# Leaf rows of four fetched trees: summed on GpSimd before one turn by TensorE

## The chip, the cores and the metric

One core of one Trainium2 chip runs the whole program. The metric is device time in microseconds; the median of three runs of the kernel before is 2083.43 us (2078.61 to 2083.67).

## The reference

64 images are cut into 196 tokens each; a linear map embeds a token in 256 numbers, a gated attention layer follows, and then a layer of eight binary decision trees. The trees are what the change touches (B tokens, 8 trees, 255 nodes each):

```python
logits = x @ W_in.T + b_in
decisions = (logits > 0).astype(jnp.int32).reshape(B, PAR, N_NODES)
acts = jax.nn.silu(logits).reshape(B, PAR, N_NODES)
current = jnp.zeros((B, PAR), dtype=jnp.int32)
dmap = jax.nn.one_hot(current, N_NODES, dtype=acts.dtype)
for d in range(DEPTH):                       # DEPTH = 7
    moves = jnp.take_along_axis(decisions, current[..., None], axis=2)[..., 0]
    current = (current - cur_platform) * 2 + moves + next_platform
    dmap = dmap + jax.nn.one_hot(current, N_NODES, dtype=acts.dtype)
masked = acts * dmap
out = masked.reshape(B, WIDTH) @ W_out.T
h = h + out
```

A token's output is thus the sum, over the trees, of the W_out rows of the nodes that it visits, each scaled by silu of its logit.

## The kernel before

The images go in 32 units of two (392 tokens, held as 4 groups of 98). A software pipeline has one unit in its front part (embedding, attention) while the unit before it is in its trees, and each engine has a hand-written order of one body of the loop; semaphores join the engines. Trees 4 to 7 are dense: all 256 nodes go through TensorE. For trees 0 to 3 ("gathered") only the 127 inner nodes do; the leaf that a token reaches is found, and GpSimd fetches its row (its input weights, bias and output weights, 513 floats) by an indirect DMA, one for each tree and group of tokens, into one of 8 slots, which hold two trees. VectorE takes the dot product with the token's input, ScalarE applies silu and scales the output half of the row, and TensorE adds it, turned, to the accumulator out_acc by eight transposes for each tree. Their end (rows_added) frees the slots for the tree after next.

Of the kernel before, what the change touches and what calls it, by code (L numbers as in the profile page):

```python
# [24 lines left out]
ALU = mybir.AluOpType  # L25
ACT = mybir.ActivationFunctionType
# [6 lines left out]
P = 128  # L33
# [30 lines left out]
ROW_SLOTS = 8  # L64

# [50 lines left out]
def vit_tower(nc, x, cols, tok_w, uv_w, o_w, in_w, out_w, rel, rope, anc, ident_in, out):  # L116
    ctx = ExitStack()
    with ctx:
# [47 lines left out]
        leaf_rows = sb("leaf_rows", [P, ROW_SLOTS, ROW], F32)  # L166
        leaf_at = sb("leaf_at", [HALF, GATHERED, GROUPS], U32)
# [72 lines left out]
        rows_added, held_ok = sem("rows_added"), sem("held_ok")  # L240
# [195 lines left out]
        def _(pool):  # L436
# [24 lines left out]
            def fetch_rows(i, s, g, n=None):  # L461

                if i is None:
                    return
                if g == 0 and n is not None:
                    pool.wait_ge(v_ok, GROUPS * n + 1)
                if g == 0:
                    if first(i) and s == 0:
                        pool.wait_ge(table_ok, GATHERED * 16)
                    pool.wait_ge(leaf_at_ok, GATHERED * i + s + 1)  # L470
                    if GROUPS * (s + 1) > ROW_SLOTS or not first(i):
                        pool.wait_ge(rows_added, GATHERED * i + s + 1 - ROW_SLOTS // GROUPS)
                    if s > 0 or not first(i):
                        pool.wait_ge(held_ok, GATHERED * i + s)
                    pool.tensor_tensor(held[:, :], minus_half[:, 0:1], minus_half[:, 0:1], ALU.mult).then_inc(held_ok, 1)  # L475
                pool.indirect_dma_start(  # L476
                    row_slot(s, g), None, table,
                    bass.IndirectOffsetOnAxis(ap=leaf_at[:, s, g:g + 1], axis=0),
                    element_offset=s * P * ROW).then_inc(row_landed(i, s, g)[0], 16)

# [7 lines left out]
            def body(p, i, n, nx):  # L488
                late_splits(i, n, 0)
                late_splits(i, n, 1)  # L490
                fetch_rows(i, 0, 0)
                fetch_rows(i, 0, 2)
                fetch_rows(i, 0, 1)
                fetch_rows(i, 0, 3)
                late_splits(i, n, 2)
                fetch_rows(i, 1, 0, n)
                fetch_rows(i, 1, 2)
                fetch_rows(i, 1, 1)
                fetch_rows(i, 1, 3)
                late_splits(i, n, 3)  # L500
                fetch_rows(i, 2, 0)
                fetch_rows(i, 2, 1)
                fetch_rows(i, 2, 2)
                fetch_rows(i, 2, 3)
                late_splits(i, n, 4)
                fetch_rows(i, 3, 0)
# [3 lines left out]
                norm_roots(n, 1)  # L510
                norm_roots(nx, 0)
# [16 lines left out]
        def _(act):  # L528
# [184 lines left out]
            def scale_rows(i, s):  # L713

                if i is None:
                    return
                act.wait_ge(leaf_active, GATHERED * i + s + 1)
                for g in range(GROUPS):
                    w = row_slot(s, g)[:, ROW_IN:ROW]
                    act.activation(w, w, ACT.Copy, scale=leaf_act[:, s, g:g + 1]).then_inc(rows_scaled, 1)  # L720
# [11 lines left out]
            def body(p, i, n, nx):  # L732
                silu_tree(p, 7, 1)
                copy_h(n, 0)
                ffn_x_high(i, 0)
                ffn_x_high(i, 1)
                copy_h(n, 1)
                if first(n):
                    build_rows()
                silu_tree(p, 7, 0)  # L740
                scale_rows(p, 3)
                silu_tree(i, 0, 0)
                hid_high(p, 7)
# [5 lines left out]
                hid_high(i, 0)  # L749
                make_xn(n, 1)  # L750
                silu_tree(i, 2, 0)
                norm_apply(n, 0, 2)
                norm_apply(n, 0, 3)
                make_xn(n, 2)
                make_xn(n, 3)
                hid_high(i, 1)
                x_high(nx, 0)
                xn_high(n, 0)
                silu_tree(i, 3, 0)
                leaf_number(i, 1)  # L760
                xn_high(n, 1)
                leaf_number(i, 2)
                x_high(nx, 1)
                hid_high(i, 2)
                silu_base(n)
                silu_v(n, 0)
                scale_base(n, 1)
                leaf_silu(i, 0)
                scale_rows(i, 0)
                silu_v(n, 1)  # L770
                v_high(n, 0)
                v_high(n, 1)
                scale_base(n, 0)
                silu_tree(i, 4, 1)
                hid_high(i, 3)
                silu_v(n, 2)
                v_high(n, 2)
                silu_v(n, 3)
                qk_high(n, 0)
                qk_high(n, 1)  # L780
                silu_u(n, 0)
                leaf_number(i, 3)
                v_high(n, 3)
                silu_tree(i, 4, 0)
                silu_tree(i, 5, 1)
                silu_u(n, 1)
                leaf_silu(i, 1)
                scale_rows(i, 1)
                kern_high(n, 0)
                kern_high(n, 1)  # L790
                silu_u(n, 2)
                x_high(nx, 2)
                hid_high(i, 4)
                silu_u(n, 3)
                silu_tree(i, 5, 0)
                mix_high(n, 0)
                mix_high(n, 1)
                hid_high(i, 5)
                mix_high(n, 2)
                silu_tree(i, 6, 1)  # L800
# [5 lines left out]
                scale_rows(i, 2)  # L806
                x_high(nx, 4)
                hid_high(i, 6)
                leaf_silu(i, 3)
                x_high(nx, 5)  # L810
# [3 lines left out]
                norm_apply(n, 1, 3)  # L814

# [19 lines left out]
        def _(dve):  # L835
# [216 lines left out]
            def body(p, i, n, nx):  # L1052
# [3 lines left out]
                decisions(i, 0)  # L1056
                decisions(i, 1)
                mask(i, 0)
                hid_low(p, 7)
                decisions(i, 2)  # L1060
                mask(i, 1)
                if first(n):
                    build_toward()
                hid_low(i, 0)
                decisions(i, 3)
                mask(i, 2)
                final(p)
                hid_low(i, 1)
                xn_low(n, 0)
                xn_low(n, 1)  # L1070
                residual(n, 0)
                residual(n, 1)
                hid_low(i, 2)
                leaf_dots(i, 0)
                rotate_qk(n, 1)
                decisions(i, 4)
                mask(i, 3)
                v_low(n, 0)
                decisions(i, 5)
                v_low(n, 1)  # L1080
                rotate_qk(n, 0)
                v_low(n, 2)
                qk_low(n, 0)
                qk_low(n, 1)
                hid_low(i, 3)
                leaf_dots(i, 1)
                mask(i, 4)
                v_low(n, 3)
                add_rel_bias(n, 0)
                add_rel_bias(n, 1)  # L1090
                square_relu(n, 0)
                square_relu(n, 1)
                kern_low(n, 0)
                kern_low(n, 1)
                x_low(nx, 0)
                hid_low(i, 4)
                mask(i, 5)
                gate(n, 0)
                mix_low(n, 0)
                gate(n, 1)  # L1100
                decisions(i, 6)
# [4 lines left out]
                hid_low(i, 5)  # L1106
                mix_low(n, 3)
                x_low(nx, 1)
                leaf_dots(i, 2)
                x_low(nx, 2)  # L1110
                mask(i, 6)
                update_h(n, 0)
                update_h(n, 1)
                norm_stats(n, 1, 0)
# [5 lines left out]
                decisions(i, 7)  # L1120
# [20 lines left out]
        def _(pe):  # L1141
# [230 lines left out]
            def add_rows(i, s):  # L1372
# [3 lines left out]
                pe.wait_ge(rows_scaled, GROUPS * (GATHERED * i + s + 1))  # L1376
                for m in range(DC):
                    for g in range(GROUPS):
                        at = slice(ROW_IN + m * P, ROW_IN + (m + 1) * P)
                        last = pe.matmul(out_acc[:, m, g * HALF:(g + 1) * HALF], row_slot(s, g)[:, at],  # L1380
# [15 lines left out]
            def body(p, i, n, nx):  # L1396
                make_u(i, 0)
                tree_visits(p, 4)
                make_u(i, 1)
                tree_logits(p, 5, 1)  # L1400
                tree_out(p, 3, 0)
                tree_logits(p, 6, 0)
                scores(i, 0)
                scores(i, 1)
                tree_logits(p, 6, 1)
                add_rows(p, 1)
                tree_visits(p, 5)
                make_u(i, 2)
                make_u(i, 3)
                tree_out(p, 3, 1)  # L1410
                mix(i, 0)
                mix(i, 1)
                tree_out(p, 4, 0)
                mix(i, 2)
                mix(i, 3)
                tree_out(p, 4, 1)
                tree_visits(p, 6)
                project_o(i, 0, range(0, 3))
                project_o(i, 0, range(3, EC))
                project_o(i, 1, range(0, EC))  # L1420
                tree_logits(p, 7, 0)
                embed(n, 0)
                turn_h(i, 1, 0)
                turn_h(i, 1, 1)
                embed(n, 1)
                tree_logits(p, 7, 1)
                embed(n, 2)
                tree_out(p, 5, 0)
                embed(n, 3)
                embed(n, 4)  # L1430
                embed(n, 5)
                turn_ffn_x(i, 0)
                turn_ffn_x(i, 1)
                tree_out(p, 5, 1)
                tree_visits(p, 7)
                add_rows(p, 2)
                turn_h(n, 0, 0)
                turn_h(n, 0, 1)
                tree_out(p, 6, 0)
                tree_logits(i, 0, 0)  # L1440
                tree_logits(i, 1, 0)
                if first(n):
                    turn_rows()
                tree_visits(i, 0)
                tree_out(p, 6, 1)
                tree_logits(i, 2, 0)
                add_rows(p, 3)
                find_leaf(i, 0)
                tree_visits(i, 1)
                tree_out(p, 7, 0)  # L1450
                tree_visits(i, 2)
                tree_logits(i, 3, 0)
                find_leaf(i, 1)
                tree_out(p, 7, 1)
                tree_logits(i, 4, 0)
                turn_xn(n, 0)
                turn_xn(n, 1)
                find_leaf(i, 2)
                tree_out(i, 0, 0)
                tree_out(i, 0, 1)  # L1460
                tree_out(i, 1, 0)
                turn_normed(n, 0)
                tree_out(i, 1, 1)
                tree_visits(i, 3)
# [3 lines left out]
                tree_logits(i, 4, 1)  # L1468
                tree_out(i, 2, 0)
                make_v(n, 1)  # L1470
                make_v(n, 2)
                tree_logits(i, 5, 0)
                make_v(n, 3)
                tree_out(i, 2, 1)
                add_rows(i, 0)
                find_leaf(i, 3)
# [92 lines left out]
```

## Time and profile before

| | |
|---|---|
| median time of three runs | 2083.43 us |
| profiled execution: its own time / span in the trace | 2077.75 us / 2075.9 us |
| TensorE (PE) matmuls busy | 2034.1 us, 98% |
| weight loads (PEld) busy | 1918.2 us, 92% |
| VectorE (DVE) busy | 1626.5 us, 78% |
| ScalarE (ACT) busy | 1403.7 us, 68% |
| GpSimd (POOL) busy | 728.1 us, 35% |
| mean granted TensorE clock | 0.993 |
| DMA | 163.13 MB, mean 79 GB/s |

The span is the time from the first to the last instruction of the one execution that was traced. A busy time is the union of an engine's instructions, and matmuls overlap one another, so the durations of single matmuls add up to more than TensorE's time. L1380 and the like are lines of the kernel.

### The profile page before, as it was taken

What the parts mean: (1) busy time and instruction counts of PE and PEld (TensorE: products, weight loads), DVE (VectorE), ACT (ScalarE), POOL (GpSimd) and SP (SyncE); (2) the same over time, 40 slices, a digit from 0 to 9 for tenths busy, and PEclk for the clock granted to TensorE, in tenths of its full rate; (3) what the DMA queues carried; (4) which work ended last, traced back from release to release, by engine and by line L of the source; (5) the groups of instructions that cost most, each with busy time, mean ns of one, the idle gap of its engine ahead of it and who ended that gap; (6) DMA issues with size and microseconds to landing.
All of it is one profiled execution on the core that took longest, in us unless ns stands there. A gap on an engine that the chain in (4) does not pass through costs nothing. (4 is left out here: it accounts for less than half of the span.)

```text
span 2075.9 us, 42491 instructions
## 1 busy us (share of the span) xinstructions
PE 2034.1 (98%) x13256; PEld 1918.2 (92%) x13256; DVE 1626.5 (78%) x4210; ACT 1403.7 (68%) x3085; POOL 728.1 (35%) x905
## 2 busy tenths in 40 slices
PE   6899999999999999999999999999999999999997
PEld 5799999999999999999999999999999999999997
DVE  5678878787877888777878787878778887778785
ACT  5556677667676667776666776676766667666665
POOL 3553343233332333333323432333323333333333
PEclk8999999999999999999999999999999999999999
DMA  5222232223222223222222322232222232222222
GB/s 159 82 80 80 82 85 67 69 70 92 81 75 68 77 70 86 80 74 70 73 81 81 85 66 70 70 93 80 74 70 77 70 85 81 74 68 72 73 71 78
DMA packets 81999, 163.13 MB, mean 79 GB/s; under 512 B 17102, under 2 KB 48048, under 8 KB 81968
## 3 DMA queue, kind: packets, MB, share of 16 engines
q0 software_dynamic: 40960, 103.02, 18.7%
q1 hardware_dynamic: 41008, 59.71, 9.7%
q8 instruction: 17, 0.28, 0.1%
q14 instruction: 14, 0.11, 0.0%
HBM read 148.76 MB, written 13.90 MB: 78 GB/s over the span
## 5 line engine op out<-in xcount | busy, mean ns | idle before, releaser
L476 POOL DMA_INDIRECT leaf_rows<-leaf_table,leaf_at x512 | 528.8, 1033 | 186.2 <-issue 186.2
L453 POOL TENSOR_TENSOR inv_root<-to_root,minus_half 98x8 f32<-98x8 f32 x64 | 94.8, 1481 | 748.7 <-DVE to_root L877 428.2
L1144 PE MATMUL out_acc<-hid_hi,outw_lo 128*128 128x392 f32 x768 | 285.4, 372 | 0.3 <-issue 0.2
L1144 PE MATMUL hid_ps<-ffn_x,in_lo 128*128 128x392 f32 x768 | 268.1, 349 | 7.9 <-POOL in_lo L445 6.9
L1145 PE MATMUL hid_ps<-ffn_x,in_hi 128*128 128x392 f32 x768 | 262.3, 342 | 0.0
L1146 PE MATMUL out_acc<-hid_hi,outw_hi 128*128 128x392 f32 x768 | 262.3, 341 | 0.0
L1145 PE MATMUL out_acc<-hid_lo,outw_hi 128*128 128x392 f32 x768 | 261.8, 341 | 0.0
L1146 PE MATMUL hid_ps<-ffn_x,in_hi 128*128 128x392 f32 x768 | 260.8, 340 | 0.0
L685 ACT ACTIVATE hid<-hid_ps,col 128x392 f32<-128x392 f32 x256 | 150.8, 589 | 124.0 <-DVE decide L982 89.0
L837 DVE TENSOR_TENSOR hid_lo<-hid,hid_hi 128x392 fp32r<-128x392 f32 (+1 forms) x256 | 197.4, 771 | 39.5 <-ACT hid_hi L530 38.8
L720 ACT ACTIVATE leaf_rows<-leaf_rows,leaf_act 98x256 f32<-98x256 f32 x512 | 218.7, 505 | 2.2
L998 DVE SCALAR_TENSOR_TENSOR hid<-hid_ps,hid 128x392 f32<-128x392 f32 x384 | 202.6, 554 | 3.4 <-remote 2.4
L1017 DVE CUSTOM_DVE_ANT_0 leaf_rows<-leaf_rows,leaf_x 98x257 f32<-98x257 f32 x512 | 188.2, 422 | 2.9 <-DMA leaf_rows<-leaf_table,leaf_at 2.9
L530 ACT ACTIVATE hid_hi<-hid 128x392 fp32r<-128x392 f32 (+1 forms) x256 | 176.0, 687 | 5.9 <-DVE hid L998 3.0
L530 ACT ACTIVATE x_hi<-x_raw 128x392 fp32r<-128x392 f32 x192 | 100.7, 525 | 111.8 <-PE hid_ps L1146 110.5
L982 DVE TENSOR_SCALAR decide<-hid_ps,col 128x392 bf16<-128x392 f32 x256 | 158.7, 620 | 21.1 <-PE hid_ps L1146 16.6
L475 POOL TENSOR_TENSOR held<-minus_half 98x1 f32<-98x1 f32 x128 | 33.0, 258 | 386.8 <-ACT v_full L616 185.5
L1144 PEld LDWEIGHTS hid_ps<-ffn_x,in_lo 128*128 128x128 f32 x768 | 144.9, 189 | 14.1 <-POOL in_lo L445 7.8
L1144 PEld LDWEIGHTS out_acc<-hid_hi,outw_lo 128*128 128x128 f32 x768 | 146.0, 190 | 2.9 <-issue 0.5
L1145 PEld LDWEIGHTS hid_ps<-ffn_x,in_hi 128*128 128x128 f32 x768 | 144.8, 188 | 2.8
L1145 PEld LDWEIGHTS out_acc<-hid_lo,outw_hi 128*128 128x128 f32 x768 | 145.7, 190 | 1.5
L530 ACT ACTIVATE xn<-u 128x392 fp32r<-128x392 f32 x128 | 68.2, 533 | 115.1 <-DVE u L949 111.2
(140 smaller groups left out, 5840.6 us busy)
## 6 DMA issues: line engine op xcount, KB each, us to landing
x_raw<-x SPq DMA_DIRECT2D x192, 196.0 KB, 2.4
out<-out_stage SPq DMA_DIRECT2D x32, 392.0 KB
leaf_rows<-leaf_table,leaf_at POOLq DMA_INDIRECT x512
leaf_table<-leaf_rows SPq DMA_DIRECT2D x4, 256.5 KB, 5.3
out_stage<-in_w SPq DMA_DIRECT2D x4, 256.0 KB
tok_major<-tok_w SPq DMA_DIRECT2D x3, 256.0 KB, 4.8
late_raw<-out_w SPq DMA_DIRECT2D x6, 128.0 KB
u<-uv_w SPq DMA_DIRECT2D x1, 576.0 KB, 3.8
```

Of the source, the lines that this page charges most:

```text
L453: pool.tensor_tensor(inv_root[:, 0:size], to_root[:, 0:size], minus_half[:, 0:size], ALU.pow).then_inc(roots_ok, 1)
L476: pool.indirect_dma_start(row_slot(s, g), None, table, bass.IndirectOffsetOnAxis(ap=leaf_at[:, s, g:g + 1], axis=0), element_offset=s * P ...
L530: act.activation(out, src, ACT.Copy).then_inc(done, 1)
L685: act.activation(hid_t[:, t % 2, b], hid_ps[:, t % 2, b, 0:T], ACT.Silu, bias=bias).then_inc(activated, 1)
L720: act.activation(w, w, ACT.Copy, scale=leaf_act[:, s, g:g + 1]).then_inc(rows_scaled, 1)
L837: dve.tensor_tensor(out, src, hi.bitcast(F32), ALU.subtract).then_inc(done, 1)
L982: dve.tensor_scalar(decide[:, t % 2], hid_ps[:, t % 2, 0, 0:T], c(COL_B_IN + 2 * t), 0.0, ALU.add, ALU.is_gt).then_inc(decided, 1)
L998: dve.scalar_tensor_tensor(hid_t[:, t % 2, b], hid_ps[:, t % 2, 1, 0:T], VISITED[b], hid_t[:, t % 2, b], ALU.is_ge, ALU.mult).then_inc(mas ...
L1017: dve.tensor_tensor_reduce(w, w, normed2[:, g], 1.0, 0.0, ALU.mult, ALU.add, leaf_logit[:, s, g:g + 1]).then_inc(dotted, 1)
L1144: pe.matmul(out, w[1], x_parts[0], start=start, stop=False)
L1145: pe.matmul(out, w[0], x_parts[1], start=False, stop=False)
L1146: return pe.matmul(out, w[0], x_parts[0], start=False, stop=stop)
```

## The change

The scaled output halves go to a buffer row_sum of their own: ScalarE writes tree 0's there directly and scales those of trees 1 to 3 in their slots, as before. GpSimd then adds each of these three to row_sum, token by token, with one operation over 98x1024 floats. TensorE turns row_sum into out_acc with eight transposes once per unit. Slots come free when tree 0 is scaled, and when the sums of the later trees are done. The order of the work is another one on GpSimd, ScalarE, VectorE and TensorE; of the orders of ScalarE and VectorE the diff below leaves out the lists, which hold the same calls as before.

```diff
--- before.py
+++ after.py
@@ -62,6 +62,8 @@
 PIECES = O_PIECES + GATHERED + 2 * DENSE
 ROW_IN, ROW = D + 1, 2 * D + 1
 ROW_SLOTS = 8
+SUMS = GATHERED - 1
+TREES_HELD = ROW_SLOTS // GROUPS
 
 
 def halves(t):
@@ -164,6 +166,7 @@
         bases = sb("bases", [P, 2, T], F32)
         leaf_x = sb("leaf_x", [P, GROUPS * ROW_IN], F32)
         leaf_rows = sb("leaf_rows", [P, ROW_SLOTS, ROW], F32)
+        row_sum = sb("row_sum", [HALF, GROUPS, D], F32)
         leaf_at = sb("leaf_at", [HALF, GATHERED, GROUPS], U32)
         held = sb("held", [HALF, 1], F32)
         leaf_logit = sb("leaf_logit", [HALF, GATHERED, GROUPS], F32)
@@ -237,7 +240,7 @@
         taken_ok, leaf_found, leaf_at_ok = sem("taken_ok"), sem("leaf_found"), sem("leaf_at_ok")
         rows_in = [sem(f"rows{n}_in") for n in range(ROW_SLOTS)]
         dotted, leaf_active, rows_scaled = sem("dotted"), sem("leaf_active"), sem("rows_scaled")
-        rows_added, held_ok = sem("rows_added"), sem("held_ok")
+        rows_summed, rows_added, held_ok = sem("rows_summed"), sem("rows_added"), sem("held_ok")
         toward_ok, minus_half_ok = sem("toward_ok"), sem("minus_half_ok")
         x_in = [sem(f"x{n}_in") for n in range(XRING)]
         x_hi_ok, x_lo_ok, x_used = sem("x_hi_ok"), sem("x_lo_ok"), sem("x_used")
@@ -468,8 +471,12 @@
                     if first(i) and s == 0:
                         pool.wait_ge(table_ok, GATHERED * 16)
                     pool.wait_ge(leaf_at_ok, GATHERED * i + s + 1)
-                    if GROUPS * (s + 1) > ROW_SLOTS or not first(i):
-                        pool.wait_ge(rows_added, GATHERED * i + s + 1 - ROW_SLOTS // GROUPS)
+                    if s == TREES_HELD:
+                        pool.wait_ge(rows_scaled, GROUPS * (GATHERED * i + 1))
+                    elif s > TREES_HELD:
+                        pool.wait_ge(rows_summed, SUMS * i + s - TREES_HELD)
+                    elif not first(i):
+                        pool.wait_ge(rows_summed, SUMS * i + s + 1 - TREES_HELD)
                     if s > 0 or not first(i):
                         pool.wait_ge(held_ok, GATHERED * i + s)
                     pool.tensor_tensor(held[:, :], minus_half[:, 0:1], minus_half[:, 0:1], ALU.mult).then_inc(held_ok, 1)
@@ -478,6 +485,17 @@
                     bass.IndirectOffsetOnAxis(ap=leaf_at[:, s, g:g + 1], axis=0),
                     element_offset=s * P * ROW).then_inc(row_landed(i, s, g)[0], 16)
 
+            def sum_rows(i, s):
+
+                if i is None:
+                    return
+                pool.wait_ge(rows_scaled, GROUPS * (GATHERED * i + s + 1))
+                if s > 1:
+                    pool.wait_ge(rows_summed, SUMS * i + s - 1)
+                at = GROUPS * s % ROW_SLOTS
+                pool.tensor_tensor(row_sum[:, :, :], leaf_rows[0:HALF, at:at + GROUPS, ROW_IN:ROW], row_sum[:, :, :],
+                                   ALU.add).then_inc(rows_summed, 1)
+
             def late_splits(i, n, k):
 
                 if n is not None and first(n):
@@ -488,26 +506,29 @@
             def body(p, i, n, nx):
                 late_splits(i, n, 0)
                 late_splits(i, n, 1)
+                sum_rows(p, 3)
                 fetch_rows(i, 0, 0)
-                fetch_rows(i, 0, 2)
+                late_splits(i, n, 2)
                 fetch_rows(i, 0, 1)
                 fetch_rows(i, 0, 3)
-                late_splits(i, n, 2)
+                fetch_rows(i, 0, 2)
                 fetch_rows(i, 1, 0, n)
+                fetch_rows(i, 1, 1)
+                late_splits(i, n, 3)
+                fetch_rows(i, 1, 3)
                 fetch_rows(i, 1, 2)
-                fetch_rows(i, 1, 1)
-                fetch_rows(i, 1, 3)
-                late_splits(i, n, 3)
                 fetch_rows(i, 2, 0)
+                fetch_rows(i, 2, 3)
                 fetch_rows(i, 2, 1)
                 fetch_rows(i, 2, 2)
-                fetch_rows(i, 2, 3)
                 late_splits(i, n, 4)
+                sum_rows(i, 1)
                 fetch_rows(i, 3, 0)
                 fetch_rows(i, 3, 2)
                 fetch_rows(i, 3, 1)
                 fetch_rows(i, 3, 3)
                 norm_roots(n, 1)
+                sum_rows(i, 2)
                 norm_roots(nx, 0)
 
             pool.memset(minus_half[:, :], -0.5).then_inc(minus_half_ok, 1)
@@ -715,9 +736,12 @@
                 if i is None:
                     return
                 act.wait_ge(leaf_active, GATHERED * i + s + 1)
+                if s == 0 and not first(i):
+                    act.wait_ge(rows_added, i)
                 for g in range(GROUPS):
                     w = row_slot(s, g)[:, ROW_IN:ROW]
-                    act.activation(w, w, ACT.Copy, scale=leaf_act[:, s, g:g + 1]).then_inc(rows_scaled, 1)
+                    act.activation(row_sum[:, g] if s == 0 else w, w, ACT.Copy,
+                                   scale=leaf_act[:, s, g:g + 1]).then_inc(rows_scaled, 1)

...

-            def add_rows(i, s):
-
-                if i is None:
-                    return
-                pe.wait_ge(rows_scaled, GROUPS * (GATHERED * i + s + 1))
+            def add_rows(i):
+
+                if i is None:
+                    return
+                pe.wait_ge(rows_summed, SUMS * (i + 1))
                 for m in range(DC):
                     for g in range(GROUPS):
-                        at = slice(ROW_IN + m * P, ROW_IN + (m + 1) * P)
-                        last = pe.matmul(out_acc[:, m, g * HALF:(g + 1) * HALF], row_slot(s, g)[:, at],
+                        last = pe.matmul(out_acc[:, m, g * HALF:(g + 1) * HALF], row_sum[:, g, m * P:(m + 1) * P],
                                          ident[0:HALF, 0:HALF], start=False, stop=False, is_transpose=True)
                 last.then_inc(rows_added, 1)
 
@@ -1396,84 +1419,81 @@
             def body(p, i, n, nx):
                 make_u(i, 0)
                 tree_visits(p, 4)
+                tree_logits(p, 5, 1)
+                scores(i, 0)
                 make_u(i, 1)
-                tree_logits(p, 5, 1)
-                tree_out(p, 3, 0)
                 tree_logits(p, 6, 0)
-                scores(i, 0)
                 scores(i, 1)
-                tree_logits(p, 6, 1)
-                add_rows(p, 1)
                 tree_visits(p, 5)
                 make_u(i, 2)
+                tree_logits(p, 6, 1)
                 make_u(i, 3)
-                tree_out(p, 3, 1)
+                tree_out(p, 3, 0)
                 mix(i, 0)
                 mix(i, 1)
-                tree_out(p, 4, 0)
                 mix(i, 2)
                 mix(i, 3)
-                tree_out(p, 4, 1)
                 tree_visits(p, 6)
+                tree_out(p, 3, 1)
+                tree_logits(p, 7, 0)
                 project_o(i, 0, range(0, 3))
                 project_o(i, 0, range(3, EC))
                 project_o(i, 1, range(0, EC))
-                tree_logits(p, 7, 0)
                 embed(n, 0)
                 turn_h(i, 1, 0)
                 turn_h(i, 1, 1)
+                tree_logits(p, 7, 1)
                 embed(n, 1)
-                tree_logits(p, 7, 1)
+                tree_out(p, 4, 0)
                 embed(n, 2)
-                tree_out(p, 5, 0)
+                tree_out(p, 4, 1)
                 embed(n, 3)
                 embed(n, 4)
-                embed(n, 5)
                 turn_ffn_x(i, 0)
                 turn_ffn_x(i, 1)
-                tree_out(p, 5, 1)
+                embed(n, 5)
                 tree_visits(p, 7)
-                add_rows(p, 2)
+                tree_out(p, 5, 0)
                 turn_h(n, 0, 0)
                 turn_h(n, 0, 1)
-                tree_out(p, 6, 0)
+                tree_out(p, 5, 1)
                 tree_logits(i, 0, 0)
                 tree_logits(i, 1, 0)
+                tree_visits(i, 0)
+                tree_out(p, 6, 0)
+                tree_logits(i, 2, 0)
+                find_leaf(i, 0)
                 if first(n):
                     turn_rows()
-                tree_visits(i, 0)
+                tree_visits(i, 1)
                 tree_out(p, 6, 1)
-                tree_logits(i, 2, 0)
-                add_rows(p, 3)
-                find_leaf(i, 0)
-                tree_visits(i, 1)
+                tree_logits(i, 3, 0)
+                add_rows(p)
                 tree_out(p, 7, 0)
-                tree_visits(i, 2)
-                tree_logits(i, 3, 0)
-                find_leaf(i, 1)
                 tree_out(p, 7, 1)
-                tree_logits(i, 4, 0)
                 turn_xn(n, 0)
                 turn_xn(n, 1)
-                find_leaf(i, 2)
+                tree_logits(i, 4, 0)
+                find_leaf(i, 1)
                 tree_out(i, 0, 0)
                 tree_out(i, 0, 1)
+                turn_normed(n, 0)
+                tree_visits(i, 2)
                 tree_out(i, 1, 0)
-                turn_normed(n, 0)
-                tree_out(i, 1, 1)
-                tree_visits(i, 3)
                 turn_normed(n, 1)
                 make_base(n)
                 make_v(n, 0)
-                tree_logits(i, 4, 1)
-                tree_out(i, 2, 0)
+                tree_visits(i, 3)
+                tree_out(i, 1, 1)
+                find_leaf(i, 2)
                 make_v(n, 1)
                 make_v(n, 2)
+                tree_logits(i, 4, 1)
+                find_leaf(i, 3)
+                tree_out(i, 2, 0)
                 tree_logits(i, 5, 0)
                 make_v(n, 3)
                 tree_out(i, 2, 1)
-                add_rows(i, 0)
-                find_leaf(i, 3)
 
             body(None, None, None, 0)
             body(None, None, 0, 1)

```

## Rows read from the trace of the kernel before

The columns of the first group are the stretch, its length, then PE, PEld, DVE, ACT and POOL, the granted clock, the DMA share and GB/s.

**Rows 1.** Stretches, 1000 to 1065 us: each engine's busy us (instructions), clock, DMA share.
```profile
1000.00:1065.00 65.00, 65.00 (x432) 61.64 (x431) 51.86 (x135) 44.00 (x97) 22.65 (x27) 1.00 0.30 81
```

**Rows 2.** Timeline in the loop: start us, length us, engine, line, operation.
```profile
1023.16 0.84 PE L1380 MATMUL out_acc<-ident,leaf_rows 98*128 98x98 f32 x8
1023.84 1.04 PE L1179 MATMUL front<-ident,hT 128*98 128x128 f32 x8
...
1030.37 0.84 PE L1380 MATMUL out_acc<-ident,leaf_rows 98*128 98x98 f32 x8
1031.04 0.31 PE L1368 MATMUL hid_ps<-leaf_steps,taken 128*98 128x1 bf16 x4
...
1023.67 1.72 ACT L720 ACTIVATE leaf_rows<-leaf_rows,leaf_act 98x256 f32<-98x256 f32 x4
...
1027.41 1.64 POOL L453 TENSOR_TENSOR inv_root<-to_root,minus_half 98x8 f32<-98x8 f32 x1 [9.73 <-DVE to_root L887]
```

**Rows 3.** Groups of GpSimd instructions by shape: count, busy us, mean ns, idle.
```profile
L445 POOL TENSOR_TENSOR outw_lo<-late_raw,outw_hi 128x512 fp32r<-128x512 f32 x4 | 5.4, 1352 | 0.3
```

More of the change, by code:

```diff
@@ L733, in body @@
                 silu_tree(p, 7, 1)
-                copy_h(n, 0)
                 ffn_x_high(i, 0)
                 ffn_x_high(i, 1)
+                silu_tree(p, 7, 0)
+                copy_h(n, 0)
                 copy_h(n, 1)
-                if first(n):
-                    build_rows()
-                silu_tree(p, 7, 0)
                 scale_rows(p, 3)
+                hid_high(p, 7)
                 silu_tree(i, 0, 0)
-                hid_high(p, 7)
                 norm_apply(n, 0, 0)
@@ L749, in body @@
                 hid_high(i, 0)
+                norm_apply(n, 0, 2)
                 make_xn(n, 1)
-                silu_tree(i, 2, 0)
-                norm_apply(n, 0, 2)
                 norm_apply(n, 0, 3)
                 make_xn(n, 2)
+                silu_tree(i, 2, 0)
                 make_xn(n, 3)
+                xn_high(n, 0)
                 hid_high(i, 1)
+                xn_high(n, 1)
+                silu_tree(i, 3, 0)
                 x_high(nx, 0)
-                xn_high(n, 0)
@@ L759, in body @@
-                silu_tree(i, 3, 0)
                 leaf_number(i, 1)
[L761 to L764, printed above, removed]
                 silu_base(n)
                 silu_v(n, 0)
+                hid_high(i, 2)
                 scale_base(n, 1)
+                v_high(n, 0)
+                leaf_number(i, 2)
+                silu_v(n, 1)
                 leaf_silu(i, 0)
-                scale_rows(i, 0)
-                silu_v(n, 1)
@@ L771, in body @@
-                v_high(n, 0)
+                scale_base(n, 0)
+                hid_high(i, 3)
                 v_high(n, 1)
-                scale_base(n, 0)
+                silu_v(n, 2)
                 silu_tree(i, 4, 1)
-                hid_high(i, 3)
-                silu_v(n, 2)
+                x_high(nx, 1)
                 v_high(n, 2)
-                silu_v(n, 3)
                 qk_high(n, 0)
                 qk_high(n, 1)
+                silu_tree(i, 4, 0)
+                leaf_number(i, 3)
@@ L781, in body @@
                 silu_u(n, 0)
-                leaf_number(i, 3)
-                v_high(n, 3)
[L784 to L789, printed above, removed]
+                silu_v(n, 3)
+                scale_rows(i, 0)
+                x_high(nx, 2)
+                silu_u(n, 1)
+                silu_tree(i, 5, 1)
+                kern_high(n, 0)
+                v_high(n, 3)
@@ L790, in body @@
+                hid_high(i, 4)
                 kern_high(n, 1)
                 silu_u(n, 2)
-                x_high(nx, 2)
-                hid_high(i, 4)
                 silu_u(n, 3)
+                leaf_silu(i, 1)
+                if first(n):
+                    build_rows()
                 silu_tree(i, 5, 0)
+                scale_rows(i, 1)
+                silu_tree(i, 6, 1)
                 mix_high(n, 0)
                 mix_high(n, 1)
-                hid_high(i, 5)
                 mix_high(n, 2)
-                silu_tree(i, 6, 1)
@@ L806, in body @@
                 scale_rows(i, 2)
+                hid_high(i, 5)
                 x_high(nx, 4)
-                hid_high(i, 6)
+                x_high(nx, 5)
                 leaf_silu(i, 3)
-                x_high(nx, 5)
                 norm_apply(n, 1, 0)
@@ L814, in body @@
                 norm_apply(n, 1, 3)
+                hid_high(i, 6)
             def uv_high(ns):
@@ L1056, in body @@
                 decisions(i, 0)
+                hid_low(p, 7)
+                mask(i, 0)
                 decisions(i, 1)
-                mask(i, 0)
-                hid_low(p, 7)
+                hid_low(i, 0)
                 decisions(i, 2)
                 mask(i, 1)
-                if first(n):
-                    build_toward()
-                hid_low(i, 0)
+                final(p)
                 decisions(i, 3)
-                mask(i, 2)
-                final(p)
+                xn_low(n, 0)
                 hid_low(i, 1)
-                xn_low(n, 0)
                 xn_low(n, 1)
@@ L1072, in body @@
                 residual(n, 1)
+                if first(n):
+                    build_toward()
+                x_low(nx, 0)
+                mask(i, 2)
+                leaf_dots(i, 0)
+                mask(i, 3)
                 hid_low(i, 2)
-                leaf_dots(i, 0)
                 rotate_qk(n, 1)
+                v_low(n, 0)
                 decisions(i, 4)
-                mask(i, 3)
-                v_low(n, 0)
-                decisions(i, 5)
+                rotate_qk(n, 0)
+                hid_low(i, 3)
                 v_low(n, 1)
-                rotate_qk(n, 0)
-                v_low(n, 2)
                 qk_low(n, 0)
                 qk_low(n, 1)
-                hid_low(i, 3)
+                v_low(n, 2)
+                decisions(i, 5)
+                mask(i, 4)
+                add_rel_bias(n, 0)
+                square_relu(n, 0)
                 leaf_dots(i, 1)
-                mask(i, 4)
-                v_low(n, 3)
-                add_rel_bias(n, 0)
                 add_rel_bias(n, 1)
-                square_relu(n, 0)
+                decisions(i, 6)
                 square_relu(n, 1)
                 kern_low(n, 0)
+                v_low(n, 3)
                 kern_low(n, 1)
-                x_low(nx, 0)
+                x_low(nx, 1)
                 hid_low(i, 4)
+                gate(n, 0)
                 mask(i, 5)
-                gate(n, 0)
+                gate(n, 1)
                 mix_low(n, 0)
-                gate(n, 1)
-                decisions(i, 6)
                 gate(n, 2)
@@ L1105, in body @@
                 gate(n, 3)
-                hid_low(i, 5)
                 mix_low(n, 3)
-                x_low(nx, 1)
                 leaf_dots(i, 2)
-                x_low(nx, 2)
                 mask(i, 6)
@@ L1113, in body @@
                 update_h(n, 1)
+                decisions(i, 7)
+                x_low(nx, 2)
                 norm_stats(n, 1, 0)
@@ L1119, in body @@
                 x_low(nx, 4)
-                decisions(i, 7)
+                hid_low(i, 5)
                 x_low(nx, 5)
```

## The prediction

> TensorE bounds the kernel where the change acts. In a stretch of 65 us in the middle of the loop it is busy for all 65.00 us at clock 1.00, while VectorE has 51.86, ScalarE 44.00 and GpSimd 22.65 us [rows 1]. So whatever leaves TensorE's stream leaves the time, unless a new wait replaces it.
>
> Removed: before, each of the four fetched trees has its scaled rows turned into the accumulator by eight transposes; after, one such group serves all four. A group holds TensorE from its start to the next instruction's start: 1023.84 - 1023.16 = 0.68 us and 1031.04 - 1030.37 = 0.67 us [rows 2]. Three groups fewer in each of 32 units: 32 x 3 x 0.675 = 64.8 us.
>
> Added: three GpSimd additions per unit over 98x1024 floats. The nearest row is a 128x512 subtraction at 1352 ns [rows 3]; twice its length is an estimated 2.7 us each, 8.1 us per unit. GpSimd goes from about 22 to 30 us of some 63, far from a limit. ScalarE does the same scaling into another buffer, VectorE nothing new; the rest is order.
>
> The new waits: tree 3's rows are scaled from 1023.67 to 1025.39, but GpSimd adds them only behind its power at 1027.41, which with its two followers ends near 1029.5 [rows 2]. The sum would be ready near 1032, 2 us after the last transposes started before. The order puts those transposes later by some TensorE work, so I expect little idle time, perhaps 1 to 2 us in all, since the other trees' sums come with room.
>
> Sum: 2083.4 - 64.8 + 1.4 = 2020 us. The range leaves room for a new order that waits up to 1 us per unit, or that saves some idle time at the start.
>
> The strongest way to the other side: GpSimd's sums stand ahead of row fetches in its queue and slow VectorE beside them, and TensorE waits 2.5 us in every unit, which gives 2018.6 + 80 = 2099 us.
>
> Chances: faster 0.93, the same 0.03, slower 0.04.

## The result and the profile after

The changed kernel takes 2028.48 us (median of four runs, 2028.0 to 2030.17) against 2083.34 us; the ratio is 0.9743, 95% interval 0.9726 to 0.976. It is faster by 2.6%, 54.9 us by the medians. The two traced executions, whose lines are read below, took 2077.75 us before and 2028.2 us after: 49.5 us apart, since the traced run of before (2077.75 us) was faster than all four of its timed ones (2078.61 to 2083.67 us).

The head and the busy times of the page after:

```profile
span 2026.4 us, 41146 instructions
...
PE 1973.2 (97%) x12488; PEld 1858.1 (92%) x12488; DVE 1702.8 (84%) x4210; ACT 1397.2 (69%) x3085; POOL 1001.6 (49%) x1001
```

TensorE issues 768 matmuls fewer (12488 where it issued 13256): 24 transposes in each of 32 units. It is still full inside the loop, as the stretch of one unit after shows (columns as in [rows 1]):

```profile
1000.00:1061.00 61.00, 61.00 (x393) 57.73 (x392) 52.78 (x132) 43.36 (x98) 30.08 (x28) 1.00 0.29 79
```

The output is stored once per unit, and a register move beside each store of the loop gives its period. Before and then after (engine, operation, count, shortest, median and longest ns, first and last start in us):

```profile
L370 SPq MOVE out<-out_stage x28: 29/29/29, 216.7 to 1919.4; - x28
```

```profile
L373 SPq MOVE out<-out_stage x28: 29/29/29, 219.5 to 1866.2; - x28
```

Before, (1919.4 - 216.7) / 27 = 63.06 us per unit; after, (1866.2 - 219.5) / 27 = 60.99 us. That is 2.07 us per unit, 56.0 us over the 27 periods, three groups of 0.69 us. Outside them the kernel lost 2.8 us ahead of the first of these stores and 3.7 us behind the last, although transposes went from there too. Start, loop and end in stretches, before and then after:

```profile
0.00:240.00 240.00, 209.81 (x1286) 193.09 (x1287) 170.07 (x423) 149.02 (x321) 110.14 (x179) 0.95 0.36 99
240.00:2000.00 1760.00, 1759.33 (x11555) 1664.07 (x11554) 1406.32 (x3657) 1215.21 (x2679) 593.07 (x697) 1.00 0.28 76
2000.00:2075.90 75.90, 64.92 (x419) 61.08 (x417) 50.14 (x132) 39.49 (x86) 24.88 (x29) 0.97 0.26 73
```

```profile
0.00:240.00 240.00, 205.37 (x1213) 186.40 (x1214) 174.64 (x423) 147.09 (x318) 118.52 (x182) 0.95 0.35 96
240.00:1950.00 1710.00, 1709.71 (x10938) 1616.90 (x10937) 1481.38 (x3674) 1213.80 (x2688) 844.55 (x787) 1.00 0.29 79
1950.00:2026.40 76.40, 58.15 (x341) 54.83 (x339) 46.82 (x116) 36.28 (x80) 38.50 (x34) 0.91 0.25 69
```

TensorE's idle time in the loop is 0.7 us before and 0.3 us after. It grew at the start (30.2 to 34.6 us) and at the end (11.0 to 18.3 us), and the clock in the end stretch fell from 0.97 to 0.91. The end is one chain. From the timeline after, the last unit (start us, length us):

```profile
2000.90 2.21 POOL L496 TENSOR_TENSOR row_sum<-leaf_rows,row_sum 98x1024 f32<-98x1024 f32 x1
...
2004.07 0.98 POOL L483 DMA_INDIRECT leaf_rows<-leaf_table,leaf_at  x1 [0.60 <-issue]
...
2008.91 2.19 POOL L496 TENSOR_TENSOR row_sum<-leaf_rows,row_sum 98x1024 f32<-98x1024 f32 x1
...
2010.00 1.39 DVE L1041 CUSTOM_DVE_ANT_0 leaf_rows<-leaf_rows,leaf_x 98x257 f32<-98x257 f32 x1 [2.25 <-DMA leaf_rows<-leaf_table,leaf_at]
...
2012.23 0.84 ACT L551 ACTIVATE hid_hi<-hid 128x784 fp32r<-128x784 f32 x1
2013.07 0.59 ACT L706 ACTIVATE hid<-hid_ps,leaf_col 128x392 f32<-128x392 f32 x1
...
2013.80 0.48 PE L1363 MATMUL hid_ps<-decide,toward 128*128 128x392 bf16 x1 [8.51 <-ACT hid L706]
```

Tree 1's sum (2000.90) frees the slots of tree 3's rows and stands in front of their fetches; they start at 2004.07, the dot products on VectorE wait for them in order, ScalarE waits for those, and TensorE stands still for 8.51 us. Before the change the same wait was 2.82 us.

VectorE's busy time grew by 76 us with the same 4210 instructions. Groups by shape before, and then after:

```profile
L837 DVE TENSOR_TENSOR hid_lo<-hid,hid_hi 128x784 fp32r<-128x784 f32 x128 | 124.0, 969 | 25.4 <-ACT hid_hi L530 25.0 <-issue 0.4
L837 DVE TENSOR_TENSOR qk<-u,xn 128x392 fp32r<-128x392 f32 x128 | 72.1, 563 | 23.9 <-issue 16.8 <-ACT xn L530 3.3
L998 DVE SCALAR_TENSOR_TENSOR hid<-hid_ps,hid 128x392 f32<-128x392 f32 x384 | 202.6, 554 | 3.4 <-remote 2.4 <-PE hid_ps L1339 1.1
```

```profile
L861 DVE TENSOR_TENSOR hid_lo<-hid,hid_hi 128x784 fp32r<-128x784 f32 x128 | 182.4, 1425 | 7.5 <-ACT hid_hi L551 7.3
L861 DVE TENSOR_TENSOR qk<-u,xn 128x392 fp32r<-128x392 f32 x128 | 103.9, 812 | 23.6 <-ACT xn L551 19.2
L1022 DVE SCALAR_TENSOR_TENSOR hid<-hid_ps,hid 128x392 f32<-128x392 f32 x384 | 203.3, 557 | 0.2 <-PE hid_ps L1363 0.2
L496 POOL TENSOR_TENSOR row_sum<-leaf_rows,row_sum 98x1024 f32<-98x1024 f32 x96 | 221.3, 2305 | 40.3 <-ACT leaf_rows L743 34.6 <-issue 5.6
```

Operations whose two inputs lie in SBUF became longer (969 to 1425 ns, 563 to 812 ns); one whose first input is hid_ps, in PSUM, did not (554 and 557 ns). The two rows of the last unit above show how: the dot product that starts at 2010.00 during the sum of 2008.91 to 2011.10 ends at 2011.39, though its like takes 0.42 us. Read together, it was held until the sum's end. Means alone don't show that the operations with an input in PSUM met a sum at all; a row of experiment 2 does.

### The profile page after: what moved, and what is told of

The parts are those of the page before. It is cut to its first block and busy times, and to the rows that moved or that the text cites. A ratio compares the mean times of both kernels' runs of the same rounds, so it can differ in the third digit from the quotient of the medians.

```text
span 2026.4 us, 41146 instructions
## 1 busy us (share of the span) xinstructions
PE 1973.2 (97%) x12488; PEld 1858.1 (92%) x12488; DVE 1702.8 (84%) x4210; ACT 1397.2 (69%) x3085; POOL 1001.6 (49%) x1001
## 5 line engine op out<-in xcount | busy, mean ns | idle before, releaser
L483 POOL DMA_INDIRECT leaf_rows<-leaf_table,leaf_at x512 | 582.2, 1137 | 156.0 <-issue 156.0
L861 DVE TENSOR_TENSOR hid_lo<-hid,hid_hi 128x392 fp32r<-128x392 f32 (+1 forms) x256 | 255.3, 997 | 77.3 <-ACT hid_hi L551 77.2
L1168 PE MATMUL out_acc<-hid_hi,outw_lo 128*128 128x392 f32 x768 | 300.3, 391 | 0.2 <-DVE hid_lo L861 0.2
L496 POOL TENSOR_TENSOR row_sum<-leaf_rows,row_sum 98x1024 f32<-98x1024 f32 x96 | 221.3, 2305 | 40.3 <-ACT leaf_rows L743 34.6
L1041 DVE CUSTOM_DVE_ANT_0 leaf_rows<-leaf_rows,leaf_x 98x257 f32<-98x257 f32 x512 | 195.0, 435 | 12.6 <-DMA leaf_rows<-leaf_table,leaf_at 12.6
L743 ACT ACTIVATE leaf_rows<-leaf_rows,leaf_act 98x256 f32<-98x256 f32 x384 | 163.0, 501 | 0.1
```

Of the source, the lines that this page charges most:

```text
L483: pool.indirect_dma_start(row_slot(s, g), None, table, bass.IndirectOffsetOnAxis(ap=leaf_at[:, s, g:g + 1], axis=0), element_offset=s * P ...
L496: pool.tensor_tensor(row_sum[:, :, :], leaf_rows[0:HALF, at:at + GROUPS, ROW_IN:ROW], row_sum[:, :, :], ALU.add).then_inc(rows_summed, 1)
L743: act.activation(row_sum[:, g] if s == 0 else w, w, ACT.Copy, scale=leaf_act[:, s, g:g + 1]).then_inc(rows_scaled, 1)
L861: dve.tensor_tensor(out, src, hi.bitcast(F32), ALU.subtract).then_inc(done, 1)
L1041: dve.tensor_tensor_reduce(w, w, normed2[:, g], 1.0, 0.0, ALU.mult, ALU.add, leaf_logit[:, s, g:g + 1]).then_inc(dotted, 1)
L1168: pe.matmul(out, w[1], x_parts[0], start=start, stop=False)
```

## The experiments

**1. The transposes back, in the new order.** The eight transposes are issued four times over.

```diff
                 pe.wait_ge(rows_summed, SUMS * (i + 1))
-                for m in range(DC):
+                for m in tuple(range(DC)) * 4:
                     for g in range(GROUPS):
```

> The changed kernel with each of its eight transposes issued four times per unit, so that TensorE has the load of before in the new order with the GpSimd sums (the rows are thus added four times). Theory 1 (the saving is the three groups of transposes that left TensorE's stream): the time rises by 32 x 3 x 0.675 us = 65 us, from 2028.5 to about 2093 us, with about 2.0 us more for each unit between two stores of the output. Rival (the new order itself gave a good part of the saving, by taking away waits or slack that the trace doesn't show): the time rises by clearly less, to 2050 to 2080 us, and stays below the 2083.3 us of before.

Measured: 2092.29 us (2091.66 to 2093.23), ratio to before 1.0054, interval 1.0034 to 1.0074. The store's move:

```profile
L373 SPq MOVE out<-out_stage x28: 29/29/29, 223.5 to 1924.4; - x28
```

(1924.4 - 223.5) / 27 = 63.00 us per unit, as before the change (63.06), and 63.8 us more in all than the changed kernel. The saving in the loop is the three groups of transposes. With TensorE's old load the new order and the sums give nothing of their own; they cost. The kernel is 0.5% slower than before, little but clear of the noise. In the traces the loop's 27 periods are 1.8 us shorter than before (1700.9 for 1702.7 us), but the first store comes 6.8 us later (223.5 for 216.7), and what follows the last is 165.4 us long instead of 156.5; the 8.5 us wait at the end is there too. Here the 32 transposes of a unit stand in one block, while before they were spread, which may be a part of it.

**2. The new sums, the old order.** ScalarE's and VectorE's orders of before; GpSimd's old order of fetches; TensorE's old order with one group. The places, cut from the kernel's lists (lines starting with # and ... are not in it):

```diff
# TensorE, old order
-                add_rows(p, 3)
                 find_leaf(i, 0)
                 tree_visits(i, 1)
+                add_rows(p)
                 tree_out(p, 7, 0)
# GpSimd, old order
                 late_splits(i, n, 1)
+                sum_rows(p, 3)
                 fetch_rows(i, 0, 0)
...
+                sum_rows(i, 1)
                 fetch_rows(i, 3, 0)
...
                 norm_roots(n, 1)
+                sum_rows(i, 2)
                 norm_roots(nx, 0)
```

> The new way of summing in the old order: ScalarE and VectorE have the order of before, GpSimd its old order of fetches with the three sums at the places that the change gives them, and TensorE its old order with the one group of transposes just ahead of the first product of tree 7. Theory 1 with a tight order: the saving of 65 us stays but tree 3's sum comes late for its transposes, 1 to 3 us of waiting in TensorE in each unit, so 2050 to 2100 us. Rival (the order doesn't matter, the transposes alone do): 2018 to 2032 us, no TensorE wait in the loop.

Measured: 2169.8 us (2169.34 to 2173.34), ratio to before 1.0431, interval 1.0408 to 1.0453. It is 141 us slower than the changed kernel, with the same instructions, and 69.8 us beyond the upper bound of what was expected; the wait for tree 3's sum alone doesn't account for that. TensorE's waits (engine, what it was for and for whom, us in total, times, longest):

```profile
PE out_acc L1403 <- POOL row_sum L496: 49.5, 30, 1.8
PE front L1168 <- DVE kern_parts L861: 18.6, 31, 0.7
PE front L1203 <- DVE ffn_x L861: 12.0, 31, 1.4
PE front L1168 <- ACT v_full L637: 11.5, 31, 0.9
PE hid_ps L1168 <- DVE x_lo L861: 10.9, 31, 0.4
```

One unit of it, in the timeline:

```profile
1005.34 0.97 DVE L861 TENSOR_TENSOR hid_lo<-hid,hid_hi 128x784 fp32r<-128x784 f32 x1
...
1005.50 2.84 POOL L496 TENSOR_TENSOR row_sum<-leaf_rows,row_sum 98x1024 f32<-98x1024 f32 x1 [0.20 <-issue]
...
1007.38 0.56 DVE L1022 SCALAR_TENSOR_TENSOR hid<-hid_ps,hid 128x392 f32<-128x392 f32 x1
...
1008.39 0.89 PE L1403 MATMUL out_acc<-ident,row_sum 98*128 98x98 f32 x8 [1.74 <-POOL row_sum L496]
...
1036.63 2.20 POOL L496 TENSOR_TENSOR row_sum<-leaf_rows,row_sum 98x1024 f32<-98x1024 f32 x1 [1.19 <-ACT leaf_rows L743]
1036.93 2.80 DVE L959 SCALAR_TENSOR_TENSOR bases<-bases 98x392 f32<-98x392 f32 x2
...
1040.96 0.36 PE L1168 MATMUL front<-kern_parts,v_lo 98*128 98x196 f32 x1 [0.61 <-DVE kern_parts L861]
```

The holding goes both ways: hid_lo was under way when the sum began, and the sum took 2.84 us instead of 2.2; the transposes waited 1.74 us for it. The operation at 1007.38, with an input in PSUM, lies inside the sum (1005.50 to 1008.34) and takes 0.56 us as always. The next sum holds VectorE's squares of the scores: the group of two takes 2.80 us, where a single one has a median of 0.56 us. Behind the 1.74 us wait the granted clock falls, in this stretch to 0.69:

```profile
1008.00:1013.00 5.00, 4.61 (x25) 4.17 (x25) 0.57 (x1) 3.01 (x7) 3.90 (x6) 0.69 0.30 80
```

It doesn't in most units. The next unit's wait is as long, and the clock behind it stays at 1.00:

```profile
1075.40 0.89 PE L1403 MATMUL out_acc<-ident,row_sum 98*128 98x98 f32 x8 [1.73 <-POOL row_sum L496]
```

```profile
1075.00:1080.00 5.00, 4.59 (x32) 4.37 (x33) 1.87 (x4) 3.02 (x7) 3.89 (x6) 1.00 0.30 80
```

Read in stretches of 5 us, the clock dips at 8 places in the 27 periods of the loop, and averages 0.992 there: about 0.5 us per unit. TensorE's idle time is 3.45 us per unit ((1780.4 - 1687.2) / 27), where the new order has none. Together that is 4 of the 4.95 us by which a unit is longer (65.94 for 60.99); the rest is not explained.

**3. Short sums in the new order.** The sums cover one column of each group; the rest of the sum over trees 1 to 3 is left out.

```diff
-                pool.tensor_tensor(row_sum[:, :, :], leaf_rows[0:HALF, at:at + GROUPS, ROW_IN:ROW], row_sum[:, :, :],
-                                   ALU.add).then_inc(rows_summed, 1)
+                pool.tensor_tensor(row_sum[:, :, 0:1], leaf_rows[0:HALF, at:at + GROUPS, ROW_IN:ROW_IN + 1],
+                                   row_sum[:, :, 0:1], ALU.add).then_inc(rows_summed, 1)
```

> The changed kernel with the GpSimd sums cut from 98x1024 to 98x4 elements, all waits and places kept (most of the sum over trees 1 to 3 is left out). Theory 1 (in the loop the sums are hidden; at the end of the last unit they stand in front of tree 3's fetches and hold TensorE): the time between two stores stays at 61.0 us, the wait of 8.5 us near the end shrinks by 4 to 5 us, and the whole is 2021 to 2025 us. Rival (the sums hold VectorE in every unit, and that costs time in the loop): VectorE's splits of hid go back from 1425 to about 970 ns and the time falls by 20 us or more, to 2008 us or less.

Measured: 2022.96 us (2021.1 to 2023.85), ratio to before 0.9721, interval 0.9702 to 0.9741; 5.5 us less than the changed kernel. The intervals of the two ratios overlap (the changed kernel's is 0.9726 to 0.976), and the kernel before took 2083.34 us beside the one and 2079.94 us beside the other, so the difference of the totals isn't clear of the noise; what can be told of it comes from the traces.

```profile
L373 SPq MOVE out<-out_stage x28: 29/29/29, 215.9 to 1861.6; - x28
```

```profile
L861 DVE TENSOR_TENSOR hid_lo<-hid,hid_hi 128x784 fp32r<-128x784 f32 x128 | 124.0, 969 | 65.5 <-ACT hid_hi L551 65.4
```

VectorE's split is back at 969 ns, and yet a unit takes 60.95 us, as with full sums (60.99): in the loop of the new order the sums and their hold on VectorE are free. In the traces, whose spans are 7.1 us apart, the gain comes mostly from outside: the loop's first store is 3.6 us earlier, and what follows its last store is 157.7 us long instead of 160.2. The wait near the end shrank from 8.51 to 6.36 us only, 2.1 us and not the 4 to 5 expected: the larger part of that wait is the order of fetches, dot products and dense trees, not the sums' length.

**4. Short sums in the old order.** The edits of 2 and 3 together; again most of the sum over trees 1 to 3 is left out.

> The new way of summing in the old order, with the GpSimd sums cut from 98x1024 to 98x4 elements, all waits and places kept (most of the sum over trees 1 to 3 is left out). Theory 1 (the old order fails only by the length of the sums: 2.2 to 2.8 us each, in front of TensorE's transposes and on VectorE's operations with two inputs in SBUF): without their length the old order is as fast as the new one, 2010 to 2030 us, with about 61.0 us from store to store and TensorE's wait before the transposes (1.74 us per unit) gone. Rival (the places and the added waits of the old order cost by themselves, as for the slots that now come free only after GpSimd's own sum): 2060 us or more, and TensorE still waits in every unit.

Measured: 2063.36 us (2062.51 to 2065.96), ratio to before 0.9947, interval 0.9931 to 0.9964. The time is the rival's (2060 us or more, with waits in every unit), but its theory doesn't hold alone either. The sums' length costs 2169.8 - 2063.4 = 106 us in the old order, where it cost 5.5 us in the new one. But 40 us against the same short sums in the new order stay. This run was on another chip, where before took 2075.01 us and not 2079.94 us as beside the other three experiments; by the ratios the two differences are 101 and 47 us. A unit takes (1905.9 - 215.6) / 27 = 62.60 us:

```profile
L373 SPq MOVE out<-out_stage x28: 29/29/29, 215.6 to 1905.9; - x28
```

```profile
PE front L1203 <- DVE ffn_x L861: 11.8, 31, 1.4
PE front L1168 <- ACT v_full L637: 11.3, 31, 1.0
PE front L1210 <- DVE xn L861: 10.4, 28, 0.5
```

The wait for the sum is gone from the list. In its place stand three short waits of about 0.35 us in each unit, for results that came in time before, when TensorE had 2 us more to do. They explain about 1.0 of the 1.6 us by which a unit is longer than with the new order; the rest is longer busy time of TensorE at clock 1.00, and no row says why. Nor is it shown whether the results come late by the missing transposes alone or also by the waits that the sums add.

This kernel also parts what the ends of the pipeline cost. What follows the last of these stores, for the kernel before, the changed one, the short sums in the new order, and the short sums in the old order:

```profile
1919.40:2075.90 156.50, 145.52 (x941) 136.22 (x938) 114.18 (x295) 97.41 (x215) 54.91 (x63) 0.98 0.27 75
```

```profile
1866.20:2026.40 160.20, 141.82 (x868) 132.84 (x866) 120.61 (x298) 97.39 (x216) 77.12 (x71) 0.96 0.26 71
```

```profile
1861.60:2019.30 157.70, 141.17 (x869) 132.42 (x867) 114.76 (x298) 96.49 (x214) 59.22 (x71) 0.97 0.26 72
```

```profile
1905.90:2062.00 156.10, 142.47 (x870) 131.58 (x867) 113.93 (x295) 96.81 (x214) 60.96 (x72) 0.98 0.26 74
```

TensorE is idle there for 11.0, 18.4, 16.5 and 13.6 us, and ahead of the first store for 30.1, 34.6, 33.4 and 33.5 us. The long wait in the last unit is 2.82, 8.51, 6.36 and 2.91 us.

## Why the prediction was right

The forecast was 2020 us with a range of 2007 to 2048 us; 2028.5 us was measured. The direction, the mechanism and the price of the main term held; the allowance for waits was too small, and the reading that VectorE would not be touched was wrong.

**TensorE bounds the loop, so what leaves it leaves the time: right, and it is the main cause.** TensorE was busy for 65.00 of 65 us. The change takes 24 of 32 small transposes per unit away, and a unit went from 63.06 to 60.99 us. With the eight transposes issued four times in the changed kernel, everything else kept, a unit took 63.00 us and the kernel 2092.3 us: the load of the transposes decides, and the sums and the new order by themselves save nothing. They cost: that kernel was 0.5% slower than before.

**32 x 3 x 0.675 = 64.8 us: right.** It was read from start to start of consecutive instructions (0.68 and 0.67 us for eight), not from the mean duration of 247 ns, which overlaps. Measured are 2.07 us per unit, 0.69 per group, and 63.8 us for the whole kernel when the groups are put back.

**GpSimd's sums: 2.7 us each, 8.1 per unit: a little high, and harmless in size.** They took 2.2 us undisturbed and 2.3 on average, so 6.9 us per unit. GpSimd's busy time in a unit is 30.08 us, as forecast, but partly by luck: the row fetches became longer too (1033 to 1137 ns, 16 per unit, 1.7 us). The Trainium skill ("GPSIMD Engine Reference", section "Elementwise — side-by-side cycle accounting") gives about 2.6 cycles per element for an addition of two tensors; its figure of 4497 ns for 2048 elements, halved, would be an estimated 2.25 us, and the trace agrees.

**"VectorE nothing new": wrong, without effect in the loop.** VectorE's busy time grew from 1626.5 to 1702.8 us with the same instructions. A GpSimd sum and a VectorE operation with two inputs in SBUF exclude each other: the split of hid went from 969 to 1425 ns on average, and back to 969 ns when the sums were cut to 98x4. An operation with one of its inputs in PSUM stayed at 557 ns, and took 0.56 us also where it lay inside a sum. The Trainium skill ("SBUF — State Buffer", section "Who interferes with whom") says so: a VectorE instruction with two SBUF inputs contends with a GpSimd instruction that reads SBUF, their shared port pair is an exclusive lock, and the order of issue decides who is blocked. The trace agrees in both directions: a dot product begun during a sum ended 0.29 us after it (1.39 instead of 0.42 us), and a sum begun during a split took 2.84 us instead of 2.2. In the loop this is hidden: with the sums cut short a unit took 60.95 us instead of 60.99.

**1.4 us for new waits: the step that was mis-sized.** The forecast put the danger in the loop, at tree 3's sum. There the new order leaves no wait: the sum ended at 1007.40 in one unit, and its transposes began at 1008.35. The waits came where the pipeline fills and drains, for which the prediction's sum has no term; it only allowed, in its range, for some idle time saved at the start. TensorE's idle time in the first 240 us rose from 30.2 to 34.6 us and in the last 76 us from 11.0 to 18.3 us, 11.7 us together, less the 0.4 us that the loop gained: 11.3 us. The biggest piece is one wait of 8.51 us in the last unit: tree 1's sum stands in GpSimd's queue ahead of tree 3's fetches, VectorE takes their dot products in order, and no next unit is there to fill TensorE meanwhile. It was 2.82 us before, 6.36 us with the sums cut to 98x4, and 2.91 us with the short sums in the old order: some 2 us of it are the sums' length, some 3.5 us the new order. Behind it the granted clock was 0.50 in the stretch from 2010 to 2015 us (1.2 GHz), and the matmuls from 2014.41 to 2016.70 followed each other at 0.33 us instead of 0.18. Ahead of the loop's first store and behind its last, TensorE was idle about 12 us more than before in all; about 3 us of that went with the sums cut short, about 3 us more with the old order besides. The other 6 us stay even then, and no run shows whether they are slack that the removed transposes had filled or waits for the sums. The two traces differ by 49.5 us: 60.8 us less busy time of TensorE, 11.3 us more idle time. The medians give 54.9 us, since the traced run of before was a fast one; 64.8 - 54.9 = 9.9 us is what the forecast should have had in place of its 1.4. The kernel with the transposes put back gives the same from the other side: it was 9.0 us slower than the kernel before by these medians (11 us by the ratio).

**The way to the other side (sums ahead of fetches, VectorE slowed, 2.5 us of waiting per unit): not in this kernel, but real.** With the new way of summing in the order of before the kernel took 2169.8 us, 4.3% slower than before the change. TensorE waited some 1.7 us in each unit for tree 3's sum, a further 0.6 us for scores that a sum had held up on VectorE, and shorter ones besides, 3.45 us in all. Behind the long wait the granted clock fell in 8 of the 27 periods, in one to 0.69 over 5 us, and stayed at 1.00 in the others. A unit took 65.94 us. With the sums cut to 98x4 that order took 2063.4 us, so their length cost 106 us there (101 by the ratios to before), and 5.5 us in the new order, which as a difference of totals isn't clear of the noise. The remaining 40 us between the two orders (47 by the ratios), sums short in both, are dependences of about 0.35 us each (ffn_x, v_full, xn), about 1.0 of 1.6 us per unit, and a part that isn't resolved. TensorE's idle time in the loop was 0.7 us before the change, so these results had come in time then; that the removed transposes had covered them is the likely reading, and the waits that the sums add were not parted from it. The new order thus gives no saving while TensorE has its old load, and most of it once it is relieved: of 2.07 us per unit the old order kept 0.46, and that only with the sums cut short. Which single moves in the four orders matter wasn't tried.

## What to carry to other kernels

When one engine is busy for the whole of a loop's period, price a removed piece of its work by the distance from start to start in the timeline, times the count; here that held to about 2%. Then look for what the removed work may have covered: in the old order the relieved engine ran into waits that cost more than the saving, so a change of the work needs its order chosen with it. Read the first and the last units by themselves, since a chain that is hidden in the loop is bare there, and place a GpSimd addition away from VectorE operations with two SBUF inputs that are urgent.

## What the runs showed of the hardware

- A GpSimd addition over 98x1024 floats takes 2.2 us alone. While it runs, VectorE operations with two SBUF inputs wait for its end (0.42 became 1.39 us, 0.97 up to 2.98 us), and it waits for one already under way (2.2 became 2.84 us). Operations with an input in PSUM are not touched (554 and 557 ns on average, 0.56 us inside a sum).
- Waits can have an after-cost: the granted clock was 0.50 from 2010 to 2015 us, where the 8.51 us wait ended at 2013.80, and matmuls of 392 columns then followed each other 0.33 us apart instead of 0.18. Behind a wait of 1.74 us it was 0.69 in one unit, and 1.00 behind a wait of 1.73 us in the next. The mean clock of the kernel in the old order was 0.985, and 0.992 with the sums cut short.
- Transposes of 98x98 floats cost about 85 ns each in a row of eight, a third of the duration that the profile gives for one (247 ns).
